# Two causal masks moved from TensorE to GpSimd, the first half's PV products gathered, in a decoder layer on eight cores

### What is the reference?

```python
q, k, v = x_norm @ Wq.T, x_norm @ Wk.T, x_norm @ Wv.T        # 512 -> 512, 128, 128
q, k = rope(q), rope(k)
scores = einsum("bkgqd,bkvd->bkgqv", qg, k) / sqrt(16)
scores = where(causal, scores, finfo(float32).min)
out = einsum("bkgqv,bkvd->bkgqd", softmax(scores), v) @ Wo.T
x = x + layernorm(out)
gate, up = xf @ w_gate.T, xf @ w_up.T                        # xf = layernorm(x) / 128; 512 -> 1376
inter_q = trunc(clip(silu(gate) * up * 128, -128, 127))
down = trunc(clip((inter_q @ w_down.T) * 128, -128, 127))
x = x + layernorm(down)
```

### Which lines change?

The probabilities of pairs 0 and 1 are no longer masked by products on TensorE. GpSimd sets the masked ones to zero behind the exponent, in eight `affine_select` operations, each of one key block and two heads, placed among its pieces of low parts (behind pieces 11, 13 and 15 of 24). For this the key positions of a core are shifted so that the mask becomes the same on all cores; positions ahead of the sequence are made invalid through zeros in V and in its column of ones. TensorE does all four V products of half 0 in one go, behind the last scores of pair 2, and waits there for all eight selects; before, they came in two parts. The sums of half 1 go to bank 7, so they no longer wait for the copy of bank 0. ScalarE rounds gu10 behind pair 2 instead of in it, copies the sums of half 0 behind the last exponent, and takes over the rounding of wd3 from VectorE. In pairs 1 to 3 one more unit of the maxima is masked by TensorE and not by VectorE.

```diff
--- before.py
+++ after.py
@@ -54,14 +54,14 @@
 OUT_SCALE = 128.0
 NEG = -1.0e38
 BIG = 3.0e38
-CAPPED = 2
+SELECTED, CAPPED = (0, 1), 2
 PIECE = 256
 CUT = -8192
 SIGN = -2147483648
 HALF_LESS = 0.5 - 2.0 ** -12
 HALF_BITS = int(np.array([HALF_LESS], np.float32).view(np.int32)[0])
 SCALE = 1.0 / np.sqrt(HD)
-T_COSK, T_SINK, T_COSQ, T_SINQ, T_MASK, T_CAP, T_EYE, T_END = np.cumsum([0, TB * HD, TB * HD, HD, HD, P, P, P]).tolist()
+T_COSK, T_SINK, T_COSQ, T_SINQ, T_MASK, T_CAP, T_VALID, T_EYE, T_END = np.cumsum([0, TB * HD, TB * HD, HD, HD, P, P, HD, P]).tolist()
 
 
 ROPE = [("K", 0), ("K", 1), ("Q", 0), ("Q", 1)]
@@ -69,9 +69,9 @@
 KT_BANK = ((1, 2), (3, 4))
 QT_BANK = (5, 6, 7, 5)
 MAX_BANK = (1, 2, 3)
-S_BANK, PV_BANK, T_BANK = (4, 5, 6), 0, 7
+S_BANK, PV_BANK, T_BANK = (4, 5, 6), (0, 7), 7
 PU = 6
-PE_MASKED = [u for u in range(NPAIR * PU) if u % PU >= (2 if u >= PU else 4)]
+PE_MASKED = [u for u in range(NPAIR * PU) if u % PU >= (1 if u >= PU else 4)]
 PARTS = ((0,), (1,), (2, 3))
 SU = 2 * len(PARTS)
 PROB0 = [sum(S - P * i for i in range(kb)) for kb in range(TB + 1)]
@@ -94,7 +94,7 @@
         u = (j + 1) * PU + LEAD + i
         ATTENTION += [("SM", j, i, u) if u < NPAIR * PU else ("S", j, i)]
         ATTENTION += [("T", j + 1)] * (i == T_AFTER)
-        ATTENTION += [("V", 0, 0), ("V", 0, 1)] * (j == 2 and i == 2) + [("V", 0, 2), ("V", 0, 3)] * (j == 2 and i == 5)
+        ATTENTION += [("V", 0, kb) for kb in range(TB)] * (j == 2 and i == SU - 1)
 ATTENTION += [("S", 3, i) for i in range(SU)] + [("V", 1, 0), ("V", 1, 1), ("O", 0), ("V", 1, 2), ("V", 1, 3)]
 ATTENTION += [("OT", 0), ("O", 1), ("W", 0, 0), ("OT", 1), ("W", 0, 1)]
 
@@ -104,16 +104,17 @@
 GU_AT = [sum(2 * CHUNKS[int(w[2])] for w in GU[:i]) for i in range(len(GU) + 1)]
 GU_LOADS = [GU[0:2], GU[2:4], GU[4:6], GU[6:8], GU[8:]]
 PAUSES = (6, 9, 12)
+SELECTS = {11: [(0, 0), (0, 1), (0, 2), (0, 3)], 13: [(1, 0), (1, 1)], 15: [(1, 2), (1, 3)]}
 WD_ALONG = ("wd1", "wd2")
 WD_SPLIT = [f"wd{i}" for i in range(len(WD_CUT) - 1)]
 
-BETWEEN = {(2, 2): "gu10", (3, 5): "gu11"}
+BETWEEN = {(2, 5): "gu10"}
 SCALAR = [("T", 0), ("H", "gu03")]
 for j in range(NPAIR):
     for i in range(SU):
         SCALAR += [("E", j, i)] + ([("H", BETWEEN[j, i])] if (j, i) in BETWEEN else [])
-        SCALAR += [("T", j + 1)] * (i == T_AFTER and j < 3) + [("O", 0)] * ((j, i) == (3, 3))
-SCALAR += [("O", 1)]
+        SCALAR += [("T", j + 1)] * (i == T_AFTER and j < 3)
+SCALAR += [("O", 0), ("H", "gu11"), ("H", "wd3"), ("O", 1)]
 
 
 def layer_kernel(nc, first_in, own_in, tables, wq_in, wv_in, wo_in, gu_in, wd_in, out):
@@ -204,6 +205,7 @@
         sd, _ = place("sd", [P, NNORM], F32)
         rstd, _ = place("rstd", [P, NNORM], F32)
         gate_scale, _ = place("gate_scale", [P, 1], F32)
+        v_scale, _ = place("v_scale", [P, 1], F32)
         minus_mean, _ = place("minus_mean", [P, 1], F32)
         assert at[0] <= 229368, at[0]
         identf = tab[:, T_EYE:T_END]
@@ -225,7 +227,7 @@
         xn_ready, xt_psum = [sem(f"xn_ready{t}") for t in range(TB)], sem("xt_psum")
         xt_copied = [sem(f"xt_copied{t}") for t in range(TB)]
         k_psum, q_psum, v_psum, v_copied = sem("k_psum"), sem("q_psum"), sem("v_psum"), sem("v_copied")
-        first_rstd = sem("first_rstd")
+        first_rstd, valid_ready = sem("first_rstd"), sem("valid_ready")
         rope_done, hi_stacked = sem("rope_done"), sem("hi_stacked")
         k_stacked, q_stacked = sem("k_stacked"), sem("q_stacked")
         kt_psum, kt_act, kt_dve = sem("kt_psum"), sem("kt_act"), sem("kt_dve")
@@ -234,7 +236,7 @@
         max_split, mt_psum, mt_copied = sem("max_split"), sem("mt_psum"), sem("mt_copied")
         score_psum, exp_done = sem("score_psum"), sem("exp_done")
         pv_psum, pv_copied, pvt_psum = sem("pv_psum"), sem("pv_copied"), sem("pvt_psum")
-        probs_capped, o_ready = sem("probs_capped"), sem("o_ready")
+        probs_masked, probs_capped, o_ready = sem("probs_masked"), sem("probs_capped"), sem("o_ready")
         ot_psum, ot_copied = sem("ot_psum"), [sem(f"ot_copied{i}") for i in range(2)]
         w_hi = {w: sem(f"{w}_hi") for w in GU + WD_SPLIT}
         w_lo = {w: sem(f"{w}_lo") for w in GU + WD_SPLIT}
@@ -342,7 +344,7 @@
             pool.memset(k3[:, :, :, MROW:MROW + 2].bitcast(F32), 1.0).then_inc(pads_ready, 1)
             pool.memset(k3[:, :, :, MROW + 2:LAST].bitcast(F32), 0.0).then_inc(pads_ready, 1)
             pool.memset(q3[:, :, MROW:LAST].bitcast(F32), 0.0).then_inc(pads_ready, 1)
-            pool.memset(vone[:, :, :, HD:2 * HD], 1.0).then_inc(pads_ready, 1)
+            pool.memset(vone[:, 1:TB, :, HD:2 * HD], 1.0).then_inc(pads_ready, 1)
             for j in range(2):
                 pool.memset(ms[j][:, :, :], 0.0).then_inc(pads_ready, 1)
             pool.memset(mask_wide[:, 0:S - P], 0.0).then_inc(masks_ready, 1)
@@ -350,21 +352,34 @@
             pool.tensor_copy(identb[:, :], identf).then_inc(masks_ready, 1)
             pool.wait_ge(tab_loaded, 16)
             pool.tensor_copy(maskb, tab[:, T_MASK:T_CAP]).then_inc(masks_ready, 1)
+            pool.tensor_copy(vone[:, 0, :, HD:2 * HD], tab[:, T_VALID:T_EYE].unsqueeze(1).broadcast_to([P, NKV, HD])).then_inc(valid_ready, 1)
 
             for t in range(TB):
                 pool.wait_ge(xn_ready[t], 1)
             pool.wait_ge(kt_zeroed, 1)
             pool.wait_ge(masks_ready, 3)
+            pool.wait_ge(valid_ready, 1)
             for n, (rows, value) in enumerate(((slice(MROW, MROW + MROWS), 1.0), (slice(MROW, MROW + 2), 0.0))):
 
                 pool.wait_ge(pads_ready, 6 + n)
                 pool.memset(kT[rows, :, 1, :].bitcast(F32), value).then_inc(pads_ready, 1)
             pool.wait_ge(pads_ready, 8)
+            pool.wait_ge(first_rstd, 1)
+            pool.tensor_tensor(v_scale[:, :], rstd[:, 0:1], tab[:, T_VALID:T_VALID + 1], ALU.mult).then_inc(valid_ready, 1)
             for i in range(2):
 
                 pool.wait_ge(hi_stacked, i + 1)
                 pool.tensor_tensor(k3[:, 2 * i:2 * i + 2, :, LAST:], rope_sum[:, 2 * i:2 * i + 2, :].rearrange(
                     "p t (h d) -> p t h d", d=HD), k3[:, 2 * i:2 * i + 2, :, 0:HD], ALU.subtract).then_inc(k_stacked, 1)
+
+            def select_probs(j, kb):
+
+                half, pair = divmod(j, 2)
+                pool.wait_ge(exp_done, j * SU + 2 * min(kb, 2) + 2)
+                p = probs_of(half, kb)[:, 2 * pair:2 * pair + 2, 0:P].rearrange("p e (h q) -> p e h q", q=QB)
+                pool.affine_select(p, p, [[0, 2], [0, G], [SHARE, QB]], ALU.is_ge, 0.0, base=SHARE - 1,
+                                   channel_multiplier=-1).then_inc(probs_masked, 1)
+
             for n, name in enumerate(GU_EARLY):
                 raw, hi, lo = weight(name)
                 pool.wait_ge(w_hi[name], 1)
@@ -375,7 +390,10 @@
                         pool.wait_ge(max_split, PAUSES.index(done) + 1)
                     cols = slice(o, o + PIECE)
                     ins = pool.tensor_tensor(lo[:, cols], raw[:, cols], hi[:, cols], ALU.subtract)
-                ins.then_inc(w_lo[name], 1)
+                    if o == raw.shape[1] - PIECE:
+                        ins.then_inc(w_lo[name], 1)
+                    for j, kb in SELECTS.get(done, ()):
+                        select_probs(j, kb)
 
             raw, hi, lo = weight("wd3")
             pool.wait_ge(scale_ready, 1)
@@ -464,9 +482,11 @@
             copy_qT(2)
             act.wait_ge(v_psum, 1)
             act.wait_ge(first_rstd, 1)
+            act.wait_ge(valid_ready, 2)
             for t in range(TB):
+                factor = rstd[:, t:t + 1] if t else v_scale[:, :]
                 act.activation(vone[:, t, :, 0:HD], ps[:, V_BANK, t * P:(t + 1) * P].rearrange("p (g d) -> p g d", d=HD),
-                               ACT.Copy, scale=rstd[:, t:t + 1]).then_inc(v_copied, 1)
+                               ACT.Copy, scale=factor).then_inc(v_copied, 1)
             copy_qT(3)
 
             def copy_oT(half):
@@ -492,7 +512,7 @@
                 elif step[0] == "O":
                     half = step[1]
                     act.wait_ge(pv_psum, TB * (half + 1))
-                    act.activation(pv_sb[half][:, :], bank(PV_BANK), ACT.Copy).then_inc(pv_copied, 1)
+                    act.activation(pv_sb[half][:, :], bank(PV_BANK[half]), ACT.Copy).then_inc(pv_copied, 1)
 
             copy_oT(0)
             for name in GU_LATE[0:2]:
@@ -680,7 +700,7 @@
                 half, pair = divmod(CAPPED, 2)
                 dve.wait_ge(exp_done, CAPPED * SU + 2 * min(kb, 2) + 2)
                 p = probs_of(half, kb)[:, 2 * pair:2 * pair + 2, 0:P]
-                dve.tensor_tensor(p, p, tab[:, T_CAP:T_EYE].unsqueeze(1).broadcast_to([P, 2, P]),
+                dve.tensor_tensor(p, p, tab[:, T_CAP:T_VALID].unsqueeze(1).broadcast_to([P, 2, P]),
                                   ALU.min).then_inc(probs_capped, 1)
 
             def copy_oT(half, part):
@@ -699,7 +719,6 @@
             low("wd0")
```

(43 more changed lines are left out.)

### Where does the old version spend its time?

One profiled execution on the slowest core, in us unless ns is written; L12 is line 12 of the kernel. 1 busy time (PEld: TensorE's weight loads), 2 busy tenths in 40 slices (PEclk: granted clock), 3 DMA queues, 4 the chain that ended last, 5 costly groups with the idle time before them and its releaser, 6 DMA issues.

```text
span 84.8 us, 1383 instructions; the slowest of 8 cores (83.9 to 84.8 us)
## 1 busy us (share of the span) xinstructions
PE 73.3 (86%) x482; PEld 55.5 (65%) x482; DVE 69.8 (82%) x164; ACT 52.5 (62%) x91; POOL 35.6 (42%) x48
## 2 busy tenths in 40 slices
PE   3981989999879999999998979999999999999300
PEld 1340979999679657675555457746888889999200
DVE  4656892979989899898999885799999979972990
ACT  6023653319999999999889458945991329208130
POOL 7960169420875448193596591000896000000000
PEclk9999999999999999999999999999999999999995
DMA  0989989999999999999700000000000000000003
GB/s 16 241 112 334 339 302 335 332 348 336 336 321 313 348 359 351 345 344 326 276 11 0 0 0 8 0 0 0 0 0 0 0 0 0 0 8 0 0 0 124
DMA packets 2742, 13.08 MB, mean 154 GB/s; under 512 B 304, under 2 KB 816, under 8 KB 1712
## 3 DMA queue, kind: packets, MB, share of 16 engines
q1 hardware_dynamic: 2592, 12.86, 47.4%
q10 hardware_dynamic: 144, 0.13, 0.4%
HBM read 12.73 MB, written 0.26 MB: 153 GB/s over the span
## 4 chain that ended last, share of the span: by engine, by line
PE 62%; DVE 18%; DMA 6%; ACT 6%; issue 3%; SPq 1%; DVEq 0%
PE ps L1059 18%; PE ps L816 7%; DMA x<-first 6%; PE ps L943 6%; PE ps L909 5%; PE ps L1075 5%; PE ps L967 5%; PE ps L989 4%; PE ps L811 3%; PE ps L859 3%; ACT probs L490 2%; PE ps L1018 2%; DVE kT L618 2%; DVE rope_sum L602 2%; PE ps L977 1%
## 5 line engine op out<-in xcount | busy, mean ns | idle before, releaser
L377 POOL TENSOR_TENSOR gul<-gu_raw,guh 128x256 fp32r<-128x256 f32 x24 | 19.9, 858 | 13.9 <-ACT guh L423 8.7
L490 ACT ACTIVATE probs<-ps 128x384 f32<-128x384 f32 (+1 forms) x24 | 11.5, 533 | 0.9 <-PE ps L943 0.2
L943 PE MATMUL ps<-qT,kT 128*128 128x256 f32 (+2 forms) x32 | 10.3, 385 | 0.0
L909 PE MATMUL ps<-kT,qT 128*128 128x512 f32 (+2 forms) x24 | 8.7, 387 | 0.8 <-ACT qT L437 0.7
L386 POOL TENSOR_TENSOR wdl<-wd_raw,wdh 128x256 fp32r<-128x256 f32 x4 | 5.4, 1371 | 8.4 <-DVE gate_scale L743 8.4
L859 PE MATMUL ps<-warm 128*128 128x512 bf16 x23 | 7.0, 451 | 1.3 <-POOL warm L338 1.3
L647 DVE TENSOR_REDUCE mx<-ps 128x1 f32<-128x384 f32 (+2 forms) x14 | 7.3, 553 | 0.7 <-PE ps L921 0.7
L1059 PE MATMUL ps<-gul,x2h 128*128 128x512 f32 (+1 forms) x24 | 6.9, 368 | 0.0
L394 ACT ACTIVATE sd<-mv,epsc 128x1 f32<-128x1 f32 x8 | 2.2, 291 | 7.2 <-DVE mv L564 7.2
L653 DVE CUSTOM_DVE_ANT_0 ps<-ps,mask_wide 128x512 f32<-128x512 f32 (+1 forms) x10 | 6.4, 690 | 0.2 <-PE ps L909 0.2
L423 ACT ACTIVATE guh<-gu_raw 128x1024 fp32r<-128x1024 f32 x6 | 6.4, 1070 | 0.0
(11 more groups left out here) (127 smaller groups left out, 189.5 us busy)
## 6 DMA issues: line engine op xcount, KB each, us to landing
gu_raw<-gu SPq DMA_DIRECT2D x4, 1024.0 KB, 15.8
wd_raw<-wd SPq DMA_DIRECT2D x1, 2816.0 KB, 16.3
gu_raw<-gu SPq DMA_DIRECT2D x1, 1408.0 KB, 25.7
x<-first SPq DMA_DIRECT2D x4, 256.0 KB, 5.6
wq<-wq SPq DMA_DIRECT2D x1, 1024.0 KB, 9.1
wo_raw<-wo SPq DMA_DIRECT2D x1, 1024.0 KB, 22.8
wk<-first SPq DMA_DIRECT2D x1, 256.0 KB, 5.6
own<-own SPq DMA_DIRECT2D x1, 256.0 KB, 9.7
```

What stands on the lines that cost most here:

```text
L377: ins = pool.tensor_tensor(lo[:, cols], raw[:, cols], hi[:, cols], ALU.subtract)
L490: act.activation(probs[half][:, 2 * pair + e, o:end], ps[:, S_BANK[n % len(S_BANK)], 0:end - o], ACT.Exp, scale=float(SCALE)).then_inc(exp ...
L909: ins = pe.matmul(blocks(max_bank(u), n * len(heads)).rearrange("p (e k) q -> p e k q", k=n), qT[:, j, qb * P:(qb + 1) * P], kT[:, j, head ...
L943: ins = pe.matmul(dst, kT[:, j, e, kb * P:(kb + 1) * P], src, start=(kb < TB - 1), stop=(j == CAPPED and kb == PARTS[part][-1]), skip_grou ...
```

### How long did it take before?

| | before |
|---|---|
| measured time | 87.15 us, median of 3 (87.15 to 87.48) |
| profiled execution | 87.0 us, span of its slowest core 84.8 us |
| spans of the 8 cores | 83.9 to 84.8 us |
| PE (TensorE) busy | 73.3 us (86%) |
| DVE (VectorE) busy | 69.8 us (82%) |
| ACT (ScalarE) busy | 52.5 us (62%) |
| POOL (GpSimd) busy | 35.6 us (42%) |
| mean granted TensorE clock | 0.981 to 0.990 of full speed |

### What happened to the run time?

Change in run time: +0.39%.

The changed kernel takes 87.41 us (median of 22 executions, 86.88 to 88.06), the one before 87.1 us beside it (22 executions). The ratio is 1.0039, 95% interval 1.0022 to 1.0056: 0.3 us slower. The span of the slowest core of the profiled execution is 85.8 us.

What follows compares the result with a forecast made beforehand. The prediction took the readiness of GpSimd's eight selects for half 0's V products as the bound: plus 0.9 us for late masks, minus 0.3 for the bank 0 wait, about 0.6 us slower, so 87.7 us, range 86.4 to 89.1.

Steps and rivals of the forecast that it cites:

- late masks: Before half 0's V products: TensorE asks for masks at about 40.6 us, gets them at 41.5, about 0.9 us late.
- bank wait: Half 1's old wait for the bank 0 copy, 45.43 to 46.06 us, goes but exponents replace it; counted minus 0.3 us.
- The mask products taken from TensorE win nothing: From 30 to 40 us ScalarE has no wait of note, so time freed on TensorE is given no gain.
- The eight selects decide: GpSimd's masks, ready at 34.3 + 2.8 + 8s us with select time s estimated at 0.55, gate half 0's V products.
- its way to 86.6 us: With a select of 0.4 us or less nothing waits and the bank 0 wait is gone; chance of faster 0.33.
- Every 0.1 us more in a select costs 0.8 us: On GpSimd, eight selects before half 0's V products; above 0.44 us each, every further 0.1 us delays by 0.8 us.
- Pair 3's exponents end 0.6 us later: On ScalarE, pair 3's exponents end at 47.3 us with late masks, against about 46.7 before.
- ScalarE's longer series with wd3's rounding: Behind the exponents, ScalarE's serial copies and roundings, one rounding of 1.06 us longer, carry the lateness to the output projection.

### Why the prediction came out in direction and range, and not in its reasons

The prediction was 87.7 us (86.4 to 89.1), 0.6 us slower; measured is 87.41 us, 0.3 us slower (ratio 1.0039, 1.0022 to 1.0056). That it came so near is luck: it added 0.9 us for late masks and took off 0.3 us for a bank wait, neither arrived at the end of the exponents, and a loss that it didn't have made the 0.3 us.

Some names first. Half 0 is the attention output of pairs 0 and 1, half 1 that of pairs 2 and 3; the reciprocal is VectorE's first step on the sums of half 0. wd0 is the first part of the down weight, gu10 and wd3 are other parts of weights. A weight part is rounded to its high part, and the low part is raw minus high. A cap is VectorE's causal mask of one key block of pair 2, a select GpSimd's of one block of pair 0 or 1. The split is VectorE's parting of a pair's row maxima into a high and a low part (8 numbers per partition), without which the next pair's exponents can't start. Times in this part are counted from the first exponent of a core, unless the text gives core 0's own.

The main cause of the measured 0.3 us is none of the prediction's terms: VectorE is late for the sums of half 0. The reciprocal of these sums stands 17.55 us behind the first exponent instead of 17.14, and the first products of the feed-forward stage at 27.23 instead of 26.82. What makes it late is the queue behind the load of wd (rounding of wd0, two caps of pair 2, low part of wd0), in which the two caps take 1.82 us in seven of eight cores, instead of 0.75 or 1.28, beside GpSimd's four pieces of gu10. With these pieces held back until the caps were done, the caps were at 0.75 again, and the reciprocal at 17.14 to 17.17 in the three cores in which wd had landed early enough. With the queue itself taken apart (the caps first, the low part of wd0 in three pieces behind the sums) and nothing else changed, the reciprocal was at 17.14 to 17.18 in all cores, the products at 26.89 and the kernel level with the one before (0.9986, 0.9932 to 1.0040). That interval just reaches the changed kernel's 1.0039, which comes from other chips; that the lateness is gone is shown by the trace, not by the time alone.

Point by point:

- **The mask products taken from TensorE win nothing, since ScalarE is packed up to 40 us.** Right in the outcome, since the last exponent ends at 15.42 us against 15.43 before, but wrong in the reason. On core 0 the six exponents between two copies of maxima took 3.29 us before and 2.62 without the mask products; the row had hidden waits of 0.04 to 0.12 us between them. The copy of pair 2's maxima came 0.57 us earlier (5.30 instead of 5.87) and that of pair 3's 1.17 us (9.46 instead of 10.63), the rest of this because the rounding of gu10 no longer stands ahead of it. Then it was lost: ScalarE waited 0.87 us for the copy of pair 3's maxima, rounded gu10 behind it (1.06 us), and waited 0.84 us for pair 3's scores behind the V products.
- **The eight selects decide: ready at 41.5 us, 0.9 us late.** This step failed. A select was taken as 0.55 us; it took 0.45 us, and 0.40 from one to the next. The last one ended at 40.11 us on core 0, 0.68 us ahead of the V products at 40.79. Nor is it so that nothing waits when the masks are in time: ScalarE's two exponents and its rounding were to cover the V products, but the rounding ended at 42.85 us and the next exponent could start only at 43.69. That is one reason why a select near 0.4 us, which the prediction had as its way to 86.6 us, did not give that time. Ahead of the V products TensorE waited 0.97 us, and not for a select but for VectorE's split of pair 3's maxima, whose cast of 128x8 elements took 0.69 instead of 0.17 us beside a piece of GpSimd. The prediction looked at how long GpSimd's work lasts, and not at what runs beside it on VectorE. The Trainium skill, "SBUF — State Buffer", section "Who interferes with whom", says that a VectorE cast in a two-port mode and a GpSimd instruction lock each other out for a whole instruction, and that a VectorE operation with two inputs in SBUF contends with a GpSimd one that reads SBUF. The trace agrees: the cast went from 0.17 to 0.69 us and ended at 39.34, beside a GpSimd piece of 0.71 us that ended at 39.31, and a cap went from 0.42 to 0.95 us.
- **Every 0.1 us more in a select costs 0.8 us.** Too low, and not at work here. With each select done twice the masks came 5.78 us later on core 0, where eight times the added 0.45 us would be 3.6, since four of them took 0.84 us each beside VectorE's work. The kernel took 95.78 us, also because TensorE's granted clock was 0.50, the lower of its two levels (1.2 GHz), behind 5.37 us without work, and the V products took 4.50 instead of 2.36 us on that core.
- **Pair 3's exponents end 0.6 us later, and so does all behind them.** Failed with the step above: they end when they ended (15.42 against 15.43 us).
- **ScalarE's longer series with wd3's rounding carries the lateness to the output projection.** Not so: on core 0 its second copy of sums starts 17.97 us behind the first exponent (48.92 less 30.95), against 17.96 before (48.57 less 30.61), and waits for TensorE. Taking wd3 from VectorE even proved necessary for the repair as it was placed: in the kernel before, where VectorE keeps it, the same repair made the kernel slower (1.0163, 1.0092 to 1.0235).
- **Minus 0.3 us for the old wait on bank 0.** It did go, but the exponents took its place: the V products of half 1 begin at 14.82 against 14.81.

What failed was the attribution, and it matters. By the prediction one would make the selects shorter or fewer, and they have 0.68 us to spare. The gain of the change was there, behind VectorE: with the queue taken apart and GpSimd's pieces kept off the split, the kernel took 0.990 of the time before (0.9861 to 0.9940). With the pieces kept off the split alone, the last exponent ended 0.69 us earlier, but the reciprocal stood at 17.62 us, some 0.24 us earlier than in the changed kernel on the same chip (17.86), and the time did not fall (1.0170, 1.0116 to 1.0225). Moving gu10's rounding alone, in the kernel before, made the caps 1.82 us long and the kernel slower by 2.6% (1.0259, 1.0197 to 1.0320), or 2.3 us. Of this 0.63 us were on ScalarE, and about 1 us came at VectorE, from the longer caps and a later load together.

Late sums can cost more than their own lateness. In that last run one core's TensorE waited 2.11 us for half 0's output; its granted clock was 0.50 over the next 3.1 us, and it came to the products 0.9 us later still, while a core that waited 1.37 us kept a clock of 1.00. The same stood in two cores of the changed kernel on the second chip and in two cores of the run with the pieces kept off the split alone (waits of 2.30 and 2.31 us). The measured time is that of the slowest core, so one such core sets it. In the first comparison, which the prediction was about, TensorE waited 0.67 to 0.99 us for that output in the traced execution and no clock fell there.

Left open: how the 0.3 us changes with the moment at which wd lands. On a second chip, where wd0's rounding began at 14.3 instead of 12.8 us, the changed kernel stood at 1.0089 (1.0029 to 1.0148); the kernel before has the same queue but its trace was not taken there. Nor was the changed kernel run beside the two repairs, which come from a third chip. And the run with the order of the queue changed has every cap ahead of the load, so it doesn't say how much of the 0.41 us is the longer caps and how much the longer low part in three cores.

### What carries over to other kernels?

When work is moved to GpSimd, or a producer is moved so that GpSimd's old work shifts, list what VectorE runs in those microseconds: a short operation on the critical path can wait for a whole GpSimd instruction, however small it is itself. An engine with little idle time in a stage and a load in the middle of its queue is a second limit just behind the first, so an edit that brings the first limit forward is judged only once that queue is out of the way. A merged line of a profile without a wait beside it can still hide short waits: compare its length with the number of its operations. Put what needs the late load behind what the other engines wait for, into gaps that exist: the same order lost 1.6% in the kernel without the gap. And look at every core: the slowest one here was at times the one whose TensorE had waited longest and then ran at half its clock.

### What did the runs show of the hardware?

- An `affine_select` of 128x256 float32 on GpSimd took 438 to 460 ns in all cores of the changed kernel, one every 0.40 us, less than the 0.71 us of a subtraction of the same size there; beside VectorE's cast and subtraction of 128x1024 and its caps four of them took 0.84 us each on average.
- A cast of eight elements per partition on VectorE took 0.17 us alone and 0.69 us beside GpSimd's subtractions; a cap (the minimum of two inputs in SBUF, 128x256 float32) took 0.42 us alone and 0.95 beside them.
- The distance from the start of wd0's rounding to the reciprocal, with three operations between them, was 3.21 or 3.22 us in 13 cores of two kernels: where nothing ran beside it, this in-order queue behind a load was the same to 0.01 us.
- After 5.37 us in which TensorE had nothing to do, its granted clock was 0.50 over the next 5.7 us (45.80 to 51.50) and 0.98 from 51.5 on. The 32 V products behind that wait took 4.50 instead of 2.36 us.
- In five cores of three runs TensorE waited 2.11 to 2.31 us for half 0's output; the granted clock was 0.50 in a stretch behind each of these waits, and the products came 10.56 to 11.11 us behind the reciprocal instead of 9.66 to 9.75 in the other cores of these runs. In the kernels before and after, with waits of 0.44 and of 0.67 to 0.99 us, it did not fall there.
